# Graph aggregation and mixture of experts on eight cores: another order of loads and layer norm, more warm-up products, padded operands

### What does this kernel compute?

```python
def layernorm(x): return (x - mean(x)) / sqrt(var(x) + 1e-5)
def conv(x, a, eps, W, b):                 # 3 layers
    ax = a @ x                             # (4096 x 4096) @ (4096 x 128), f32
    h = ax + (1 + eps) * ax
    for i in range(3): h = relu(h @ W[i].T + b[i])
    return h
merged = concat(conv(layernorm(x), adj, ...), conv(x2, adj, ...))
x = x + merged @ Wm.T + bm
f = layernorm(x)
gates = softmax(f @ gW + gb); top 2 of 4 experts, softmax of their gates as weights
x = x + shared_mlp(f) + sum(weight * expert_mlp(f) over the two)
```

### Which lines change?

- Loads: x of group g+2 is loaded behind group g's chunks, one group further ahead; the first x2 group is issued from ScalarE's queue; all constants come behind the last chunk, each with its own semaphore.
- ScalarE normalises x of group g+1 behind the chunks of group g; VectorE takes the moments and the shift of group g+2 at the end of group g.
- GpSimd keeps its order of x2 low halves and rstd; it now also fills w_ext and brow_ext and does the arithmetic of brow, which was VectorE's.
- TensorE: 18 warm-up products for 14, and 3 filler products behind each v = 1 tile of chunk 0. The last two chunks are taken chunk by chunk for the first half.
- w_ext, wT, sel and brow_ext have 128 rows for 14.

```diff
-WARM_UP = 14
+WARM_UP = 18
+BRIDGE = 3
...
             load_x(0)
-            load_x2(0)
-            for g in range(XG):
+            load_chunk(0)
+            load_x(1)
+            load_chunk(1)
+            load_x2(1)
+            load_x(2)
+            for g in range(1, XG):
                 load_chunk(CPG * g)
-                if g == 0:
-                    load_chunk(1)
-                if g + 1 < XG:
-                    load_x(g + 1)
-                if g > 0:
-                    load_chunk(CPG * g + 1)
+                load_chunk(CPG * g + 1)
                 if g + 1 < XG:
                     load_x2(g + 1)
-                if g == XG // 2 - 1:
-                    sp.dma_start(cst[:], consts).then_inc(const_landed, 16)
...
+                if g + 2 < XG:
+                    load_x(g + 2)
...
# gpsimd
-            for g in range(AHEAD):
-                inverse_stds(g)
-            for g in range(1, XG):
-                split_x2(g)
-                if g + 1 < XG:
-                    inverse_stds(g + 1)
...
+            for g in range(XG + 1):
+
+                if g >= 2:
+                    split_x2(g - 1)
+                if g < XG:
+                    inverse_stds(g)
...
# scalar
+            act.dma_start(x2_slot(0), by_tile(x2_rows[0])).then_inc(x2_landed[0], 16)
...
             split_chunk(1)
+            normalise_x(1, range(T))
+            split_z(1, range(T))
             for g in range(1, XG):
                 split_chunk(CPG * g)
-                normalise_x(g, range(T))
-                split_z(g, range(T))
                 split_chunk(CPG * g + 1)
...
+                if g + 1 < XG:
+                    normalise_x(g + 1, range(T))
+                    split_z(g + 1, range(T))
...
# vector
+            x_moments(1)
             split_chunk(1)
-            x_moments(1)
             split_x2(1)
+            x_shift(1)
+            x_moments(2)
+            x_shift(2)
             for g in range(1, XG):
-                x_shift(g)
                 split_chunk(CPG * g)
-                if g + 1 < XG:
-                    x_moments(g + 1)
                 split_z(g, range(T), z_hi_act, g + 1)
                 split_chunk(CPG * g + 1)
+                if g + 2 < XG:
+                    x_moments(g + 2)
                 if g + 1 < XG:
                     split_x2(g + 1)
-                if g == XG - 3:
-                    setup()
+                if g + 2 < XG:
+                    x_shift(g + 2)
+            scales()
...
# tensor
+            fillers(WARM_UP)
             pe.wait_ge(x2_hi_first, 1)
...
                             ins = aggregate(agg[v], c, v, k, everything, start=(c == 0 and k == 0), stop=False)
+                            if c == 0 and v == 1:
+                                fillers(BRIDGE)
...
-            for v in (1, 0):
-                for c in range(CHUNKS - LAST, CHUNKS):
...
+            for c in range(CHUNKS - LAST, CHUNKS):
+                pe.wait_ge(*x2_lo_signal(c // CPG))
+                pe.wait_ge(adj_lo_ready, ready(c))
+                pe.wait_ge(z_lo_ready, z_lo_count(c))
+                for v in (1, 0):
                     for k in range(CW):
...
-                    dst = ps(ROWS_BANK, part)[0:WROWS, tile_cols(t - part.tiles[0])]
+                    dst = ps(ROWS_BANK, part)[:, tile_cols(t - part.tiles[0])]
```

More of the change, by code:

```diff
@@ L25 @@
 CUT = 2
-AHEAD = 2
-WARM_UP = 14
+WARM_UP = 18
+BRIDGE = 3
 LN_EPS = 1e-5
@@ L70 @@
 SCALAR_TAIL = (
-    (0, "input", 0), (1, "partial", 0), (0, "conv", 0), (0, "conv", 2), (0, "conv", 4), (1, "conv", 0),
-    (1, "conv", 2), (1, "conv", 4), (0, "features", 0), (0, "mlp", 0), (0, "mlp", 1), (0, "exp", 0),
+    (0, "input", 0), (1, "partial", 0), (0, "first", 0), (0, "conv", 0), (0, "conv", 2), (0, "conv", 4), (1, "conv", 0),
+    (1, "conv", 2), (1, "conv", 4), (0, "sel", 0), (0, "features", 0), (0, "mlp", 0), (0, "mlp", 1), (0, "exp", 0),
     (0, "mlp", 2), (0, "mlp", 3), (0, "mlp", 4), (0, "exp", 1), (1, "features", 0), (0, "mlp", 5),
@@ L88 @@
 GPSIMD_TAIL = (
-    (0, "rstd", 0), (1, "rstd", 0),
+    (0, "rstd", 0), (0, "brow", 0), (1, "rstd", 0), (0, "brow", 1),
 )
@@ L149, in gnn_moe_kernel @@
         y = sb("y", [P, ROWS])
-        wT = sb("wT", [WROWS, ROWS], F32R)
+        wT = sb("wT", [P, ROWS], F32R)
         cst = sb("cst", [P, C_COLS])
-        sel = sb("sel", [WROWS, 2 * P], F32R)
+        sel = sb("sel", [P, 2 * P], F32R)
         bcol = sb("bcol", [P, B_COLS])
@@ L157, in gnn_moe_kernel @@
         brow_lo = sb("brow_lo", [WROWS, P])
-        brow_ext = sb("brow_ext", [WROWS, P], F32R)
+        brow_part = sb("brow_part", [WROWS, P])
+        brow_ext = sb("brow_ext", [P, P], F32R)
         scale = sb("scale", [P, 2])
@@ L180, in gnn_moe_kernel @@
         gw_norm = sb("gw_norm", [P, T, NEXP])
-        w_ext = sb("w_ext", [P, T, WROWS], F32R)
+        w_ext = sb("w_ext", [P, T, P], F32R)
         banks = ctx.enter_context(nc.psum_tensor("banks", [P, 8, ROWS], F32))
@@ L200, in gnn_moe_kernel @@
         x2_landed = [sem(f"x2_landed{g}") for g in range(XG)]
-        const_landed, weights_landed, own_x_landed = sem("const_landed"), sem("weights_landed"), sem("own_x_landed")
+        consts_landed, bias_cols_landed, bias_bc_landed, brow_landed = (
+            sem("consts_landed"), sem("bias_cols_landed"), sem("bias_bc_landed"), sem("brow_landed"))
+        weights_landed, w_exp2_landed, own_x_landed = (
+            sem("weights_landed"), sem("w_exp2_landed"), sem("own_x_landed"))
         gate_bias_landed, stored = sem("gate_bias_landed"), sem("stored")
@@ L209, in gnn_moe_kernel @@
             sem("ln_part"), sem("ln_stats"), sem("rstd_step"), sem("rstd_ready"))
-        setup_step, dve_setup, act_setup, pool_setup, eps_ready, warm_ready = (
-            sem("setup_step"), sem("dve_setup"), sem("act_setup"), sem("pool_setup"), sem("eps_ready"),
-            sem("warm_ready"))
+        scale_ready, sel_ready, first_lo_ready, eps_ready, warm_ready = (
+            sem("scale_ready"), sem("sel_ready"), sem("first_lo_ready"), sem("eps_ready"), sem("warm_ready"))
+        w_ext_ready, brow_step, brow_ready = sem("w_ext_ready"), sem("brow_step"), sem("brow_ready")
         idle_ready, shift_ready = sem("idle_ready"), sem("shift_ready")
@@ L301, in _ @@
             load_x(0)
-            load_x2(0)
-            for g in range(XG):
-                load_chunk(CPG * g)
-                if g == 0:
-                    load_chunk(1)
-                if g + 1 < XG:
-                    load_x(g + 1)
-                if g > 0:
-                    load_chunk(CPG * g + 1)
+            load_chunk(0)
[4 more added lines that the diff above has]
+            for g in range(1, XG):
+                load_chunk(CPG * g)
+                load_chunk(CPG * g + 1)
                 if g + 1 < XG:
                     load_x2(g + 1)
-                if g == XG // 2 - 1:
-                    sp.dma_start(cst[:], consts).then_inc(const_landed, 16)
-                    sp.dma_start(bcol[:], bias_cols).then_inc(const_landed, 16)
-                    sp.dma_start(bbc[:], bias_bc.partition_broadcast(P)).then_inc(const_landed, 16)
-                    sp.dma_start(brow[:], bias_rows).then_inc(const_landed, 16)
+                if g + 2 < XG:
+                    load_x(g + 2)
+            sp.dma_start(bbc[:], bias_bc.partition_broadcast(P)).then_inc(bias_bc_landed, 16)
+            sp.dma_start(bcol[:], bias_cols).then_inc(bias_cols_landed, 16)
             sp.dma_start(w_plain[:], weights).then_inc(weights_landed, 16)
-            sp.dma_start(w_exp2[:], w_exp2_in).then_inc(weights_landed, 16)
             sp.dma_start(x_bias[:], own_x.rearrange("(p t) f -> p (t f)", t=T)).then_inc(own_x_landed, 16)
+            sp.dma_start(cst[:], consts).then_inc(consts_landed, 16)
+            sp.dma_start(w_exp2[:], w_exp2_in).then_inc(w_exp2_landed, 16)
+            sp.dma_start(brow[:], bias_rows).then_inc(brow_landed, 16)
             gate_bias_row = bias_cols.rearrange("p b -> b p")[B_GATE, 0:NEXP]
@@ L333, in _ @@
             nc.gpsimd.memset(mhalf[:], -0.5).then_inc(eps_ready, 1)
+            nc.gpsimd.memset(w_ext[:, :, 0:3 * NEXP].bitcast(F32), 0.0).then_inc(w_ext_ready, 1)
+            nc.gpsimd.memset(w_ext[:, :, 3 * NEXP:WROWS].bitcast(F32), 1.0).then_inc(w_ext_ready, 1)
+            nc.gpsimd.memset(w_ext[:, :, WROWS:P].bitcast(F32), 0.0).then_inc(w_ext_ready, 1)
+            nc.gpsimd.memset(brow_ext[:].bitcast(F32), 0.0).then_inc(brow_step, 1)
             pool.wait_ge(eps_ready, 2)
@@ L355, in inverse_stds @@
                 inverse_std(g, slice(0, T), rstd_step, rstd_ready, g + 1)
-            for g in range(AHEAD):
-                inverse_stds(g)
-            for g in range(1, XG):
-                split_x2(g)
-                if g + 1 < XG:
-                    inverse_stds(g + 1)
-            pool.wait_ge(first_hi_ready, 1)
-            nc.gpsimd.tensor_tensor(first_lo[:], w_plain[:, W_FIRST * P:W_COLS], first_hi[:].bitcast(F32),
```

(85 more changed lines are left out.)

1 line of the change is left out of this document (removed).

### What did one profiled run look like?

One profiled execution on the slowest core, in us unless ns is written; L12 is line 12 of the kernel. 1 busy time (PEld: TensorE's weight loads), 2 busy tenths in 40 slices (PEclk: granted clock), 3 DMA queues, 4 the chain that ended last, 5 costly groups with the idle time before them and its releaser, 6 DMA issues.

```text
span 90.5 us, 1182 instructions; the slowest of 8 cores (88.4 to 90.6 us)
## 1 busy us (share of the span) xinstructions
PE 74.5 (82%) x372; PEld 55.8 (62%) x372; DVE 59.4 (66%) x192; ACT 48.4 (53%) x93; POOL 31.0 (34%) x35
## 2 busy tenths in 40 slices
PE   4950779274999999959959939999999997999980
PEld 1310358043888888648648638899994693956760
DVE  1450994989989815979899994623556678473330
ACT  6023914496969409846934969505224358593200
POOL 1050006536969750393561267490003030000000
PEclk9999999999999999999999999999999999999997
DMA  1979999999979999999999610000000000000011
GB/s 33 244 124 296 287 331 334 289 357 245 318 187 202 215 345 360 333 290 322 318 344 346 228 50 0 0 7 0 0 0 0 0 0 0 4 0 7 0 58 58
DMA packets 6610, 14.78 MB, mean 163 GB/s; under 512 B 1342, under 2 KB 1996, under 8 KB 6476
## 3 DMA queue, kind: packets, MB, share of 16 engines
q1 hardware_dynamic: 6604, 14.71, 55.1%
HBM read 14.45 MB, written 0.26 MB: 162 GB/s over the span
## 4 chain that ended last, share of the span: by engine, by line
PE 36%; SPq 18%; DMA 18%; DVE 11%; ACT 5%; POOL 4%; issue 4%; POOLq 1%; ACTq 0%
DMA adj_raw<-in_adj_dram 18%; PE banks L765 6%; PE banks L771 5%; PE banks L768 5%; PE banks L913 4%; SPq L299 4%; DVE adj_lo L490 4%; PE banks L816 4%; SPq L288 4%; ACT adj_hi L391 4%; SPq L291 3%; POOL rstd L344 3%; PE banks L880 3%; SPq L317 2%; PE banks L830 2%
## 5 line engine op out<-in xcount | busy, mean ns | idle before, releaser
L765 PE MATMUL banks<-adj_hi,z_hi 128*128 128x512 f32 (+1 forms) x72 | 27.7, 385 | 10.8 <-DVE adj_lo L490 7.2
L771 PE MATMUL banks<-adj_lo,z_hi 128*128 128x512 f32 (+1 forms) x72 | 26.6, 370 | 0.5 <-DVE adj_lo L490 0.5
L768 PE MATMUL banks<-adj_hi,z_lo 128*128 128x512 f32 (+1 forms) x72 | 26.4, 367 | 0.0
L490 DVE TENSOR_TENSOR adj_lo<-adj_raw,adj_hi 128x1024 fp32r<-128x1024 f32 (+1 forms) x18 | 19.7, 1102 | 7.1 <-ACT adj_hi L391 7.0
L765 PEld LDWEIGHTS banks<-adj_hi,z_hi 128*128 128x128 f32 x72 | 13.5, 188 | 15.9 <-DVE adj_lo L490 9.3
L391 ACT ACTIVATE adj_hi<-adj_raw 128x1024 fp32r<-128x1024 f32 (+1 forms) x18 | 16.8, 954 | 8.7 <-DMA adj_raw<-in_adj_dram 8.7
L397 ACT ACTIVATE z_raw<-z_raw,shift,rstd 128x128 f32<-128x128 f32 x30 | 12.5, 486 | 9.2 <-DVE shift L527 9.2
L338 POOL TENSOR_TENSOR var<-mv,eps 128x4 f32<-128x4 f32 (+1 forms) x10 | 4.8, 479 | 36.8 <-DVE mv L502 36.8
L771 PEld LDWEIGHTS banks<-adj_lo,z_hi 128*128 128x128 f32 x72 | 13.5, 188 | 3.6 <-DVE adj_lo L490 1.3
L430 ACT ACTIVATE work<-banks,bcol 128x256 f32<-128x256 f32 x22 | 9.7, 476 | 9.8 <-PE banks L816 6.5
L768 PEld LDWEIGHTS banks<-adj_hi,z_lo 128*128 128x128 f32 x72 | 13.6, 188 | 2.1
(11 more groups left out here) (82 smaller groups left out, 74.4 us busy)
## 6 DMA issues: line engine op xcount, KB each, us to landing
adj_raw<-in_adj_dram SPq DMA_DIRECT2D x14, 512.0 KB, 16.1
z_raw<-in_x_dram SPq DMA_DIRECT2D x16, 256.0 KB, 14.1
w_plain<-in_weights_dram SPq DMA_DIRECT2D x1, 1152.0 KB, 15.6
adj_raw<-in_adj_dram SPq DMA_DIRECT2D x4, 256.0 KB, 6.8
x_bias<-in_own_x_dram SPq DMA_DIRECT2D x1, 256.0 KB, 17.5
out_dram<-y SPq DMA_DIRECT2D x2, 128.0 KB, 1.7
cst<-in_consts_dram SPq DMA_DIRECT2D x1, 201.0 KB
w_exp<-in_w_exp_dram SPq DMA_DIRECT2D x1, 128.0 KB, 17.5
```

What stands on the lines that cost most here:

```text
L490: nc.vector.tensor_tensor(adj_lo[:, c, cols], adj_raw[:, c, cols], adj_hi[:, c % SPLIT_RING, cols].bitcast(F32), ALU.subtract).then_inc(ad ...
L765: nc.tensor.matmul(dst, zh, ah, start=start, stop=False)
L768: nc.tensor.matmul(dst, zl, ah, start=False, stop=False)
L771: return nc.tensor.matmul(dst, zh, al, start=False, stop=stop)
```

### How fast was the old version?

| | |
|---|---|
| time, median of 3 | 93.48 us (92.61 to 94.24) |
| the profiled execution | 92.36 us, span of its slowest core 90.6 us |
| spans of the eight cores | 88.4 to 90.6 us |
| TensorE busy | 74.5 us (82%) |
| VectorE, ScalarE, GpSimd busy | 59.4, 48.4, 31.0 us |
| granted TensorE clock from 12 to 16 us | 0.50 |
| granted clock from 18 us on | 1.00 |
| TensorE idle, waiting for adj_lo (4 to 60 us) | 5.2 us, 4 times |
| start of one aggregation product to the next, clock 1.00 (19.15 to 19.38 us) | 0.23 us |
| VectorE's bias arithmetic (setup), 46.49 to 48.78 us | 2.3 us |
| DMA from 26 to 28, 28 to 30, 30 to 32 us | 117, 235, 210 GB/s |

### What happened to the run time?

The edit cost 7.0% of the run time.

The change makes the kernel slower: 98.86 us (median of 4, 98.23 to 99.94) beside 93.05 us for the kernel before (median of 4), a ratio of 1.070 with an interval of 1.055 to 1.085. These medians hold executions of a second, slower state of the chip as well, while every ratio and interval in this document is of the fast executions alone (here 98.66 beside 92.24 us, medians).

The account below looks back on a forecast made before the run. Aggregation bounds the kernel, with VectorE becoming the pace at 7.6 us a turn; chunk 13 comes 6.1 us later, less half a microsecond for the bridged start: 93.5 + 5.5 = 99.0 us, range 94.5 to 102.5.

Parts of the forecast that it names:

- VectorE as the pace of the loop: Aggregation loop: VectorE's turn grows from 4.97 to about 7.6 us, above TensorE's 5.5 us, in each of five groups.
- its own steps up to the cast: VectorE's turn in the loop: its work before the x2 cast takes 4.30 us, the cast 0.42 us more.
- GpSimd's three steps: VectorE's turn: it sits through GpSimd's x2 low half and rstd work, 1.29 + 0.29 + 1.01 = 2.59 us.
- Start of chunk 2: Loop entry: adj_lo of chunk 2 starts at 18.5 us for 16.95, behind moments 1 and 2 and shift 2's wait.
- The sum: Whole kernel: chunk 13 at 58.4 us against 52.26, 6.1 us later; less half a microsecond, 99.0 us.
- The tail: Behind the loop: some 30 us, dense on TensorE, keeps its length; padding 14 rows to 128 changes no streamed columns.
- The early fillers: Kernel start: bridging it with filler products on TensorE saves half a microsecond.
- The way to the other side: Loop: GpSimd overlaps VectorE's wait, TensorE's 5.5 us rules, kernel takes 88.5 us; faster by over 2% given 0.14.
- the bridge: Kernel start: the bridged start on TensorE, for which half a microsecond was taken off the forecast.

Follow-up runs that it names:

- the two best variants: Kernel after with rstd ahead of the x2 step and moments earlier, without and with chunk 2 ahead of group 1's layer norm: ratios 1.021 and 1.015.

### Why was the prediction right, and where its terms were off?

The main cause is the wait that the change puts into VectorE's list. Directly behind its cast of x2 of group g+1 VectorE needs rstd of group g+2, and GpSimd makes that only after the low half of the same x2. The change made the kernel 7.0% slower (98.86 us, ratio 1.070). With the wait cut from 2.65 to 0.56 us a turn, by one reordering on each of the two engines, it was 2.1% (93.03 us beside 91.51, in another set of runs). Put alone into the kernel before, by the order of two GpSimd steps and nothing else, the wait made 103.72 us of 90.99 us.

- **VectorE as the pace of the loop.** Held. Every turn (two chunks of adj) was 7.25 us, more than the 5.5 us in which TensorE takes a group's 24 products at full clock, and TensorE waited 6.9 us in five places for adj_lo, 3.1 us of it ahead of chunk 2. Before, it was 5.2 us in four places. Ahead of chunks 4 and 6 TensorE hardly waited (0.5 us), since it still had work left from a stretch at half clock up to 27.8 us; from chunk 8 on it waited 1.1 us in each turn. The turn was forecast at 7.6 us; its own steps up to the cast took 4.14 us for 4.30 (20.47 to 24.61), and GpSimd's three steps 2.52 us from start to end (25.08 to 27.60) with handovers under 0.1 us, where 2.59 and some 0.3 had been put in. The mechanism was right, the term 0.35 us too large, five times.
- **Start of chunk 2.** Mis-sized: 18.5 us forecast, 20.47 us on the slowest core, 18.7 to 20.5 us over the eight. The estimate had moments and a wait for the shift in 1.55 us. The trace adds to the 16.95 us of before 0.12 us of lateness, 1.34 us of moments, 1.39 us up to the shift (rstd of group 2, asked for directly behind the moments that it is made from), 0.16 us of shift, and 0.51 us in which adj_hi of chunk 2 stood behind the layer norm on ScalarE.
- **The sum.** Chunk 13 was forecast at 58.4 us and came at 58.45, because a start 2 us too early and five turns 0.35 us too long cancel. Outside the loop the tail was 1.1 us shorter than assumed, 0.3 us were lost between chunk 13 and the tail and 0.4 us outside the spans, and the kernel before took 93.05 us, not 93.5: some 0.8 us less in all, where half a microsecond had been taken off for another reason. So the mechanism was foreseen, but that 99.0 us fell so near 98.86 is luck.
- **The tail.** Taken as unchanged, since the padding of 14 rows to 128 changes no count of columns; it is 1.1 us shorter (31.7 for 32.8 us from the first product on 256 columns to the end, on core 2 and five others; on core 6, whose granted clock fell to 0.50 in the tail, it took 33.5 us). The count is indeed the same, but the stretch from the first product on the gate weights to the last ten output products takes 3.5 us for 5.0, on all eight cores alike. The padding is the likely cause; no run made it alone.
- **The early fillers.** Half a microsecond was taken off the forecast for them. No run tests them alone. The first aggregation product came at 8.92 us for 7.08 on core 2, and in the mean of the eight cores at 7.7 us before and 7.8 us after. From 8 to 18 us the granted clock fell to 0.50 (1.2 GHz) on one core of the eight, before on three. Whatever this brings is lost ahead of chunk 2, where TensorE stands idle for 3.1 us on core 2.
- **The way to the other side**, that GpSimd overlaps VectorE's wait and the loop runs at TensorE's pace: it did not happen, and two attempts to bring it about show why it is hard. With rstd alone moved ahead the kernel took 96.31 us beside 90.99; the wait fell from 2.65 to 1.18 us and the shift grew from 0.16 to 1.25 us beside GpSimd's step. With the moments earlier too it took 93.03 us beside 91.51, and rstd grew from 1.01 to 1.87 us under VectorE's large subtractions.
- **The late start as a cause by itself** is small: with chunk 2 brought back to 17.2 us, and nothing else, the kernel took 97.36 us beside 90.99 us, a ratio of 1.069, because the next turn took 8.6 us for the same rstd. In the two pairs with rstd moved ahead the same edit was worth 0.5 and 0.3 us, the second inside the noise.

Still open: the last 1.5 to 2%, or 1.2 to 1.5 us. Of it 0.4 us is time outside the spans of the cores. In the two best variants a turn is 6.25 us with 0.56 us of wait and 1.1 us of collision left in it; against TensorE's 5.5 us that is, as an estimate, up to 5 x 0.75 = 3.8 us, enough to explain the rest, but no run removed those. What the new order of loads, the constants behind adj and the bridge are worth once VectorE has slack was not shown.

### What carries over to other kernels?

Before loads are moved ahead, write down, for each engine, the list of steps and the step of another engine that each waits for. A result that is asked for directly behind the step that starts its maker costs the maker's whole time (here 2.65 us), every turn, however early the data came in. Between VectorE and GpSimd moving a step is not enough to hide it: look in the trace for small operations that suddenly last as long as the other engine's large one, and count waits and collisions together, since the first turns into the second.

### What did the runs show of the hardware that was not expected?

A shift of 4 elements a partition took 0.16 us alone and 1.25 us when it began 0.07 us behind GpSimd's 1.29 us subtraction; it ended with it. The other way round, rstd took 1.01 us alone and 1.87 us beside VectorE's adj_lo. The moments' statistics took 0.86 us alone and, in the kernel before, 0.87 us inside GpSimd's subtraction. The Trainium skill, "SBUF — State Buffer", section "SBUF: two separate sides", has it that a VectorE operation with two SBUF inputs and a GpSimd operation that reads SBUF exclude each other for a whole instruction, the first one winning. By that rule the shift (moments and rstd as inputs) must wait out the x2 step and the moments, with one input, need not: the trace agrees in both, 1.25 us for the one and 0.86 us for the other.

The granted clock still fell, though TensorE was given fillers. On core 2 it did so twice. The stretches of the kernel after, core 2 (us, busy us of PE, PEld, DVE, ACT, POOL with instructions, clock, DMA share, GB/s):

```profile
12.00:14.00 2.00, 2.00 (x6) 0.99 (x5) 1.97 (x12) 0.18 (x1) 0.10 (x1) 0.50 0.96 315
22.00:24.00 2.00, 2.00 (x5) 1.57 (x6) 2.00 (x6) 1.97 (x5) 0.00 (x0) 0.50 1.00 279
24.00:26.00 2.00, 2.00 (x6) 1.56 (x5) 0.97 (x8) 1.48 (x2) 0.92 (x1) 0.50 1.01 287
26.00:28.00 2.00, 2.00 (x6) 1.56 (x6) 0.36 (x2) 0.16 (x1) 1.53 (x3) 0.55 0.99 312
28.00:30.00 2.00, 2.00 (x11) 1.62 (x10) 2.00 (x3) 1.97 (x5) 0.00 (x0) 1.00 1.01 303
```

The second fall, after 3.1 us without a product ahead of chunk 2, halves the pace of the products of group 1 (6 in 2 us for 11). Seven of the eight cores show such a fall between 18 and 28 us, before the change two did; the first fall, from 12 to 14 us, is on core 2 alone. The second does not carry to the end of this kernel: TensorE has caught up by the last turns, where it stands idle ahead of chunk 12 again (its timeline after):

```profile
57.99 0.50 PE L792 MATMUL banks<-adj_hi,z_hi 128*128 128x512 f32 x1 [1.10 <-DVE adj_lo L524]
```
